# Attention values turned in 32x32 blocks on VectorE, own PSUM banks for queries, keys and values, low part of the heads on GpSimd

## The diff under test

Heads are assigned to rows and columns in another order (`by_head`, and the index into `v_aug`). `turn_values` turns the bank of values in 32x32 blocks, each in its place, on VectorE into SBUF, `divide` divides there, and `turn_heads` turns the divided heads back. `head_rows`, the copy on ScalarE and the second turn on TensorE are gone. ScalarE takes the high part of the heads from SBUF and GpSimd the low part. Queries are now projected into `misc[2]`, keys into `misc[1]` and values into `misc[0]`, and the steps stand in other slots. The loads of the biases for queries and keys are issued by ScalarE instead of SyncE.

```diff
-        heads_t = two(sb, "heads_t", [P, 2, S])
-        inv_sum = sb("inv_sum", [P, 16])
-        heads = sb("heads", [P, ST, D])
+        turned = sb("turned", [P, 2, S // VW, VW])
+        inv_sum = sb("inv_sum", [P, 2, S // VW])
+        heads = sb("heads", [P, 2, S // VW, VW])
+        ot = sb("ot", [P, DC, S])
         ot_hi = sb("ot_hi", [P, DC, S], F32R)
...
-            return ap.rearrange("p a (g c d) -> p a c g d", c=DC, d=HD) if n[1] in "qk" else ap
+            return ap.rearrange("p a (x y d) -> p a y x d", x=4, d=HD) if n[1] in "qk" else ap
...
+                if there(fin):
+                    eng.wait_ge(act_ot, done(fin))
+                    for i in range(DC):
+                        last = g.tensor_tensor(ot_lo[:, i, :], ot[:, i, :], ot_hi[:, i, :].bitcast(F32), ALU.subtract)
+                    last.then_inc(pool_ot, 1)
...
-            def from_values(it, pair):
-                eng.wait_ge(pe_av, G * it + 2 * pair + 2)
-                wait(eng, pe_tr, 2 * (it - 1) + pair + 1)
-                a.activation(heads_t[pair][:, :, :].rearrange("p g s -> p (g s)"), av_bank[:, :], ACT.Copy).then_inc(act_av, 1)
...
+            for n in ("sq", "sk", "cq", "ck"):
+                for i in range(DC):
+                    for half in range(2):
+                        a.dma_start(qk_bias[n][HALF * half:HALF * (half + 1), i:i + 1],
+                                    b_dram[n].rearrange("(x c g d) -> c g x d", x=4, c=DC, d=HD)[i, half],
+                                    allow_slow_non_contiguous=True).then_inc(ld_bias, 16)
+                if n == "sk":
+                    for k in range(2):
+                        halve(k)
...
                     if p == 0:
...
-                        if there(now):
-                            minus_max(now, 1)
+                        if there(norm - 1) and is_cross(norm - 1):
+                            eng.wait_ge(pe_x2t, done_cross(norm - 1))
+                            wait(eng, pe_lg, done_cross(norm - 2))
+                            a.activation(x2t[:, :, :].rearrange("p c t -> p (c t)"), misc[1][:, :], ACT.Copy).then_inc(act_x2t, 1)
+                    if p == 1 and there(now):
+                        minus_max(now, 1)
+                    if p == 2:
+                        if there(proj):
+                            high_part(proj, "q", 2, pe_q, act_q)
                         if there(fin):
-                            from_values(fin, 1)
-                    if p == 2 and there(proj):
-                        high_part(proj, "q", 1, pe_q, act_q)
+                            eng.wait_ge(dve_ot, done(fin))
+                            wait(eng, pe_wo, done(fin - 1))
+                            a.activation(ot_hi[:, :, :], ot[:, :, :], ACT.Copy).then_inc(act_ot, 1)
                     if p == 3 and there(proj):
-                        high_part(proj, "k", 2, pe_k, act_k)
-                    if p == 4:
-                        if there(fin):
-                            eng.wait_ge(pe_ot, done(fin))
-                            wait(eng, pe_wo, done(fin - 1))
-                            a.activation(ot_hi[:, :, :].rearrange("p c t -> p (c t)"), misc[0][:, :], ACT.Copy).then_inc(act_ot, 1)
+                        high_part(proj, "k", 1, pe_k, act_k)
+                    if p == 5:
                         if there(smax):
                             minus_max(smax, 0)
-                    if p == 5:
-                        if there(now):
-                            from_values(now, 0)
                         if there(proj):
...
                             a.activation(v_aug[proj % NSTK][:, :, :, 0:HD].rearrange("p t h d -> p (t h) d"),
-                                         misc[1][:, :].rearrange("p (k d) -> p k d", d=HD), ACT.Copy).then_inc(act_v, 1)
+                                         misc[0][:, :].rearrange("p (k d) -> p k d", d=HD), ACT.Copy).then_inc(act_v, 1)
                     if p == 6 and there(turn):
...
-                        a.activation(xt_hi[:, :, :].rearrange("p c t -> p (c t)"), misc[0][:, :], ACT.Copy).then_inc(act_xt, 1)
-                    if p == 7:
-                        if there(turn) and is_cross(turn):
-                            eng.wait_ge(pe_ct, done_cross(turn))
-                            wait(eng, pe_v, done(proj))
-                            a.activation(ct_hi[:, :, :].rearrange("p c t -> p (c t)"), misc[1][:, :], ACT.Copy).then_inc(act_ct, 1)
...
-            def divide(it, pair):
-                eng.wait_ge(pe_tr, 2 * it + pair + 1)
-                got = (misc[0] if pair else misc[2])[:, :].rearrange("p (k w) -> p k w", w=VW)
-                v.reciprocal(inv_sum[:, :], got[:, :, HD]).then_inc(dve_inv, 1)
-                eng.wait_ge(dve_inv, 2 * it + pair + 1)
-                wait(eng, pe_ot, done(it - 1))
-                v.tensor_tensor(
-                    heads[:, :, pair * P:(pair + 1) * P].rearrange("p t (k d) -> p t k d", d=HD),
-                    got[:, :, 0:HD].rearrange("p (t k) d -> p t k d", t=ST),
-                    inv_sum[:, :].rearrange("p (t k) -> p t k", t=ST).unsqueeze(3).to_broadcast([P, ST, 8, HD]),
-                    ALU.mult).then_inc(dve_tr, 1)
+            def turn_values(it, g):
+                eng.wait_ge(pe_av, G * it + 2 * g + 2)
+                wait(eng, dve_heads, 2 * it + g)
+                v.transpose(turned[:, :, :, :].rearrange("p a b w -> p (a b w)"), av_bank[:, :]).then_inc(dve_turned, 1)
+            def divide(it, g):
+                eng.wait_ge(dve_turned, 2 * it + g + 1)
+                v.reciprocal(inv_sum[:, :, :], turned[:, :, :, HD]).then_inc(dve_inv, 1)
+                eng.wait_ge(dve_inv, 2 * it + g + 1)
+                wait(eng, dve_ot, done(it - 1))
+                v.tensor_tensor(heads[:, :, :, HD * g:HD * (g + 1)].rearrange("p a b d -> p (a b) d"),
+                                turned[:, :, :, 0:HD].rearrange("p a b d -> p (a b) d"),
+                                inv_sum[:, :, :].rearrange("p a b -> p (a b)").unsqueeze(2).to_broadcast([P, 2 * S // VW, HD]),
+                                ALU.mult).then_inc(dve_heads, 1)
+            def turn_heads(it):
+                eng.wait_ge(dve_heads, 2 * it + 2)
+                wait(eng, act_ot, done(it - 1))
+                wait(eng, pool_ot, done(it - 1))
+                v.transpose(ot[:, :, :].rearrange("p c t -> p (c t)"),
+                            heads[:, :, :, :].rearrange("p a b w -> p (a b w)")).then_inc(dve_ot, 1)
...
-                            divide(fin, 0)
-                    if p == 1 and there(norm - 1) and is_cross(norm - 1):
+                            turn_values(fin, 1)
+                    if p == 1 and there(fin):
+                        divide(fin, 1)
+                        turn_heads(fin)
...
-                    if p == 2:
-                        if there(proj):
-                            low_part(proj, "q", 1, act_q, dve_q)
-                        if there(fin):
-                            divide(fin, 1)
                     if p == 3 and there(proj):
-                        low_part(proj, "k", 2, act_k, dve_k)
-                    if p == 4 and there(fin):
-                        eng.wait_ge(act_ot, done(fin))
-                        v.tensor_tensor(ot_lo[:, :, :].rearrange("p c t -> p (c t)"), misc[0][:, :],
-                                        ot_hi[:, :, :].rearrange("p c t -> p (c t)").bitcast(F32), ALU.subtract).then_inc(dve_ot, 1)
-                    if p == 6:
+                        low_part(proj, "q", 2, act_q, dve_q)
+                    if p == 4 and there(proj):
+                        low_part(proj, "k", 1, act_k, dve_k)
+                    if p == 5 and there(now):
+                        turn_values(now, 0)
+                        divide(now, 0)
+                    if p == 6 and there(turn):
...
                                             x_in[fin % NX][:, :, :], ALU.add).then_inc(dve_y, 1)
-                        if there(turn):
-                            eng.wait_ge(act_xt, done(turn))
-                            v.tensor_tensor(xt_lo[:, :, :].rearrange("p c t -> p (c t)"), misc[0][:, :],
-                                            xt_hi[:, :, :].rearrange("p c t -> p (c t)").bitcast(F32), ALU.subtract).then_inc(dve_xt, 1)
-                    if p == 7 and there(turn) and is_cross(turn):
-                        eng.wait_ge(act_ct, done_cross(turn))
-                        v.tensor_tensor(ct_lo[:, :, :].rearrange("p c t -> p (c t)"), misc[1][:, :],
-                                        ct_hi[:, :, :].rearrange("p c t -> p (c t)").bitcast(F32), ALU.subtract).then_inc(dve_ct, 1)
+                        if there(turn) and is_cross(turn):
+                            eng.wait_ge(act_ct, done_cross(turn))
+                            v.tensor_tensor(ct_lo[:, :, :].rearrange("p c t -> p (c t)"), misc[0][:, :],
```

(154 more changed lines are left out.)

37 lines of the change are left out of this document (13 added, 24 removed).

## What the kernel has to compute

```python
def _attn(q_in, k_in, v_in, wq, bq, wk, bk, wv, bv, wo, bo, causal):
    Q = (q_in @ wq + bq).reshape(Bq, Sq, H, HD)
    Kp = (k_in @ wk + bk).reshape(Bq, Sk, H, HD)
    V = (v_in @ wv + bv).reshape(Bq, Sk, H, HD)
    scores = jnp.einsum('bqhd,bkhd->bhqk', Q, Kp) / jnp.sqrt(jnp.float32(HD))
    if causal:
        mask = jnp.tril(jnp.ones((Sq, Sk), bool))
        scores = jnp.where(mask, scores, -jnp.inf)
    a = jax.nn.softmax(scores, axis=-1)
    o = jnp.einsum('bhqk,bkhd->bqhd', a, V).reshape(Bq, Sq, Dm)
    return o @ wo + bo
...
x = _layernorm(x + _attn(x, x, x, sa_wq, ..., True), ln1_g, ln1_b)
x = _layernorm(x + _attn(x, encoder_output, encoder_output, ca_wq, ..., False), ln2_g, ln2_b)
x = _layernorm(x + _moe(x, router_w, router_b, e_w1, e_b1, e_w2, e_b2), ln3_g, ln3_b)
```

## The kernel as it stood

| | before |
|---|---|
| median of 3 runs | 1351.25 us (1348.64 to 1354.85) |
| the profiled execution's own time | 1352.56 us |
| its span | 1350.3 us |
| granted TensorE clock, mean over the span | 0.943 |
| busy: TensorE, VectorE, ScalarE, GpSimd | 1192.5, 939.7, 878.2, 574.7 us |
| TensorE busy from 100 to 360 us (self-attention) | 254.11 of 260 us |
| TensorE busy from 360 to 700 us (cross-attention) | 327.13 of 340 us |
| TensorE busy from 780 to 1300 us (experts) | 481.17 of 520 us |

### One profiled run, no edit

One profiled execution on the slowest core, in us unless ns is written; L12 is line 12 of the kernel. 1 busy time (PEld: TensorE's weight loads), 2 busy tenths in 40 slices (PEclk: granted clock), 3 DMA queues, 4 the chain that ended last, 5 costly groups with the idle time before them and its releaser, 6 DMA issues. The chain is left out here.

```text
span 1350.3 us, 33183 instructions
## 1 busy us (share of the span) xinstructions
PE 1192.5 (88%) x11655; PEld 1014.7 (75%) x11655; DVE 939.7 (70%) x1700; ACT 878.2 (65%) x1724; POOL 574.7 (43%) x801
## 2 busy tenths in 40 slices
PE   4479999999999999999987129999999999999965
PEld 3367777777776777777755028999999999999833
DVE  2346666666777777777773587888888888788636
ACT  2145555555556666666654028999999999899744
POOL 3003434434434334242444262555545555544348
PEclk8689999999999999999998558999999999999978
DMA  4887886887887878878530138777767677767265
GB/s 122 151 164 158 160 164 156 156 161 173 169 169 169 159 166 157 163 163 153 128 62 17 37 118 287 239 242 241 235 222 227 226 240 239 229 228 226 83 205 182
DMA packets 170374, 234.54 MB, mean 174 GB/s; under 512 B 20640, under 2 KB 130720, under 8 KB 170272
## 3 DMA queue, kind: packets, MB, share of 16 engines
q1 hardware_dynamic: 160224, 204.30, 61.2%
q0 software_dynamic: 10048, 28.85, 6.5%
HBM read 175.98 MB, written 56.39 MB: 172 GB/s over the span
## 5 line engine op out<-in xcount | busy, mean ns | idle before, releaser
L443 ACT ACTIVATE probs<-t_bank 128x768 f32<-128x768 f32 (+1 forms) x256 | 235.3, 919 | 248.8 <-PE t_bank L717 144.2
L1417 DVE TENSOR_TENSOR wl<-w_raw,wh 128x512 fp32r<-128x512 f32 x312 | 215.2, 691 | 23.9 <-ACT wh L1383 2.9
L544 DVE TENSOR_REDUCE maxima<-s_bank 128x4 f32<-128x1024 f32 x128 | 156.6, 1223 | 76.3 <-PE s_bank L680 75.3
L548 DVE TENSOR_REDUCE maxima<-s_bank 128x6 f32<-128x768 f32 x128 | 122.5, 957 | 116.6 <-PE s_bank L690 116.2
L1383 ACT ACTIVATE wh<-w_raw 128x512 fp32r<-128x512 f32 x312 | 198.9, 639 | 6.6 <-PEq L978 6.6
L1459 PE MATMUL h_bank<-xh,wh 128*128 128x256 f32 x624 | 180.4, 289 | 1.5 <-DVE xl L1421 1.5
L1459 PE MATMUL h_bank<-xl,wh 128*128 128x256 f32 x624 | 177.2, 284 | 0.0
L1459 PE MATMUL h_bank<-xh,wl 128*128 128x256 f32 x624 | 176.7, 283 | 0.0
L1441 PE MATMUL y_bank<-wh,hl 128*128 128x256 f32 x624 | 176.0, 282 | 0.0
L1441 PE MATMUL y_bank<-wh,hh 128*128 128x256 f32 x624 | 175.5, 281 | 0.5 <-DVE hl L1411 0.5
L1441 PE MATMUL y_bank<-wl,hh 128*128 128x256 f32 x624 | 175.3, 281 | 0.0
(11 more groups left out here) (272 smaller groups left out, 2946.1 us busy)
## 6 DMA issues: line engine op xcount, KB each, us to landing
w_raw<-in_L_xattn_e_w_dram SPq DMA_DIRECT2D x78, 1024.0 KB, 7.6
q_stack<-qk_bounce SPq DMA_DIRECT2D x64, 256.0 KB, 4.5
k_stack<-qk_bounce SPq DMA_DIRECT2D x64, 256.0 KB, 7.4
qk_bounce<-q_hi SPq DMA_DIRECT2D x32, 256.0 KB
qk_bounce<-q_lo SPq DMA_DIRECT2D x32, 256.0 KB
qk_bounce<-k_hi SPq DMA_DIRECT2D x32, 256.0 KB
qk_bounce<-k_lo SPq DMA_DIRECT2D x32, 256.0 KB
q_stack<-qk_bounce SPq DMA_DIRECT2D x64, 128.0 KB, 4.9
```

Of the source, the lines that this page charges most:

```text
L443: a.activation(probs[g % 2][:, 2 * (p % 2):2 * (p % 2) + 2].rearrange("p h a s -> p h (a s)")[:, :, 0:cols], t_bank[:, :].rearrange("p (h ...
L544: v.tensor_reduce(maxima[s][:, :, half, :, i].rearrange("p q c -> p c q"), s_bank[:, :].rearrange("p (c q k) -> p c q k", c=2, q=ST), axis ...
L548: v.tensor_reduce(maxima3[s][:, :, half, :, i].rearrange("p q c -> p c q"), s_bank[:, :].rearrange("p (c n) -> p c n", c=2)[:, :, 0:3 * P] ...
L1417: v.tensor_tensor(piece(wl[near.parity], j), piece(w_raw[near.parity], j), piece(wh[near.parity], j).bitcast(F32), ALU.subtract).then_inc( ...
```

## Measured

Run time went up by 1.6%.

| | before | changed |
|---|---|---|
| median | 1350.84 us (4 runs) | 1372.71 us (1367.79 to 1381.40, 4 runs) |
| ratio to before | | 1.0165, 95% interval 1.0108 to 1.0223 |
| the profiled execution's own time, its span | 1352.56, 1350.3 us | 1373.69, 1371.7 us |
| TensorE busy in the span | 1192.5 us | 1167.9 us |
| granted clock, mean over the span | 0.943 | 0.925 |

What follows compares the result with a forecast made beforehand. TensorE was taken to bound the attention stage. Removed transposes save 63 us, waits in cross-attention give back 16, leaving 47 us off; predicted 1304 us, between 1286 and 1328 us.

Steps and rivals of the forecast that it cites:

- own banks for queries, keys and values: Projections: separate banks take away short waits, counted against new waits in the longer chain to the output projection; no size given.
- the longer chain to the output projection: Ahead of the output projection: new waits, set against the short waits that own banks take away; no size given.
- the twelve transposes: TensorE, attention stage: eight of values and four of divided heads go, 0.165 us each, 1.98 us per item, 63 us over 32.
- The price of the turns: VectorE, three turns of 128x512 per item: 0.69 us each, estimated from a subtract of that size.
- the reason for the loss in cross-attention: Cross items: VectorE slots of 2.6 against 2.4 us make TensorE wait for score banks, giving back about 1 of 2 us.
- That VectorE would have too much to do: Experiments' rival: VectorE, with 20 us more work, holds up the items; changed kernel stays at 1360 us or more; no chance given.
- The way to the other side that was named: VectorE, cross items: turns at twice a subtract's time stretch items to 24 us, kernel about 1360 us; slower overall had 0.04.

## Looking back

### Why the prediction was wrong

**The main cause.** The change was forecast to take 47 us off, and the kernel became 22 us slower, because steps were moved by one slot on the way to a small transfer that TensorE needs at a fixed slot. This transfer, the placement, brings the negated row maxima into the stack of queries, 4 KB at a time, and the scores of slot 4 wait for it. The maxima are made one slot later, which left 5.3 us from their making to their use where there had been 9.2 us. The low parts of queries and keys are also made one slot later, so the 1.5 MB of stack reads that follow from them run later and are still under way when the maxima are placed; behind them a placement took up to 6.4 us from its issue to its landing. TensorE waited 44.1 us for placements from 60 to 700 us, against 12.3 us before, and 37.3 us against 1.1 us after 100 us. With the changed kernel's stack reads halved in bytes and nothing else touched (attention then computes on partly old data) it took 1321.9 us instead of 1372.7 us, while the kernel before with the same halving stayed at 1352.5 us. With the low parts alone put back one slot, and all bytes, it took 1333.8 us. The maxima alone were not put back; that their later slot is the other half of the cause is read from the traces, not shown by a run.

**The step that failed** was the sentence that own banks for queries, keys and values take away short waits, "which I count against new ones in the longer chain to the output projection". The steps that stand in other slots were looked at only for the output projection. The chain from the low part of the keys over the write to the bounce buffer (by which queries and keys are laid out anew), the read of the stacks and the placement of the maxima to the scores in slot 4 was not followed, and its waits stood at nothing in the sum. The profile of before gave signs of it: the DMA engines were busy for 0.80 of the stretch, and TensorE waited 1.1 us at 104.65 us for a placement that landed 5.9 us after its issue.

**The wait cost more than its length.** After a wait of 3.66 us the granted clock was 0.50 for 5 us, with matmuls at 0.41 instead of 0.28 us. Over the span the part of the clock that was not granted, one minus its mean times the span, was 102.9 us against 77.0 us before. TensorE's busy time fell by 24.6 us, and its idle time grew by 46.0 us; the difference, 21.4 us, is what the span grew by. With the low parts put back and the reads halved, which leaves 1.5 us of waits for placements after 100 us, the busy time fell by 41.0 us; the 16.4 us between the two go with 22.7 us more of clock that was not granted (102.9 against 80.2 us). The Trainium skill, page "TensorE: Matmul & The Clock Gate", section "HAM oscillation — how this bites in real kernels", describes the same pattern, waits for a transfer after which the matmuls start at the lower clock, time after time; here the trace agrees, with six of the thirteen windows of 20 us from 100 to 360 us at 0.83 to 0.94, where before all stood at 1.00.

**The saving was there, but the term was too large.** TensorE was the bound, and the twelve transposes counted. The forecast gave them 0.165 us each, their busy time without the overlap among themselves, 1.98 us per item. That busy time also counts moments in which the matmuls beside them run, a likely reason why less went. Eight items in the steady part of each kind, before and in the kernel with the low parts put back and the reads halved, per item:

| | item | TensorE busy | TensorE idle |
|---|---|---|---|
| self-attention, before (115.50 to 277.48 us) | 20.25 us | 19.83 us | 0.42 us |
| self-attention, late placement removed (114.75 to 262.88 us) | 18.52 us | 18.31 us | 0.21 us |
| cross-attention, before (474.52 to 647.61 us) | 21.64 us | 21.02 us | 0.62 us |
| cross-attention, late placement removed (444.94 to 609.50 us) | 20.57 us | 19.71 us | 0.86 us |

So 1.5 and 1.3 us of TensorE's busy time went per item, not 1.98 us, some 45 us over 32 items and not 63 us. The items became 1.7 and 1.1 us shorter. That kernel took 1317.1 us, 35 us less than before, inside the range of the forecast, 1286 to 1328 us, but 13 us above the 1304 us. The items alone would make some 45 us. From 640 to 700 us, the end of its attention stage, the clock was 0.82, against 0.92 before in the stretch that lies as far from the last placement (678 to 738 us), some 6 us by an estimate from these two rows; that this is part of what is missing was not tested.

**The price of the turns was right, the reason for the loss in cross-attention was not.** A turn of 128x512 took 0.71 us, forecast 0.69 us. The forecast had each cross-attention item give back 1 us of 2 us in waits for score banks, and the 1.1 us that was left looks like a hit. It is one by luck: in the table above TensorE's idle time grew by only 0.24 us per item, and most of the difference is the smaller saving. Score banks cost 1.1 us in all of cross-attention in that kernel. What TensorE waited for most there, 10.3 us, was the bank of the first half of the row maxima, which the output projection shares and which ScalarE releases; before, most of its waiting in cross-attention, 8.2 us, was for VectorE's low part of the queries. That VectorE would have too much to do was a rival here, and it fell: VectorE was busy for 987.7 us in the kernel with the low parts put back, 1333.8 us, and for 993.3 us in the changed kernel, 1372.7 us.

**The way to the other side that was named** (turns at twice the price, 1360 us) did not come about. The kernel came out slower by another way, one that no term of the sum held.

### What to carry to other kernels

When a change moves steps between slots, follow each moved step through the transfers that it triggers to the engine that needs them next, and ask what else is on the DMA engines at that moment. Measure the room from the making of the data to its use before and after: here it went from 9.2 to 5.3 us, while a placement of 4 KB transfers behind 1.5 MB of reads needed up to 9.0 us from making to landing. Do not count on another issuing queue to get past the large transfers: with the placement in ScalarE's queue the kernel took 1395.3 us. Move them, or make them smaller. Price a group of matmuls that is taken out by what the engine's busy time per item does, not by the group's own busy time: here 1.98 us became 1.5 and 1.3 us. On an engine that is 97% busy, a repeated wait of a few microseconds costs more than itself (3.66 us of waiting were followed by 5 us at half clock, 2.5 us of work lost by an estimate from the two clocks), so one late transfer per item can eat the whole of a sound saving.

### What the runs showed of the hardware

A placement (two transfers of 4 KB) took 6.3 us to land, both behind 1.5 MB of reads in the same queue and from another engine's queue, and at most 2.9 us right behind reads with half of those bytes. Where TensorE waited for one from 100 to 700 us, it landed 4.1 to 6.5 us after its issue, but for two at 2.9 and 3.6 us.

The division on VectorE took 0.42 us from PSUM in every case before. From SBUF, with two operands there, it took 0.42 us in most cases, but up to 2.14 us. In the changed kernel one of them ran beside GpSimd's addition on SBUF, from the timelines of the two engines:

```profile
194.79 1.42 POOL L382 TENSOR_TENSOR x_in<-x_in,row_so 128x256 f32<-128x256 f32 x2
```

```profile
195.18 1.32 DVE L565 TENSOR_TENSOR heads<-turned,inv_sum 128x256 f32<-128x256 f32 x1
```

It began 0.39 us into the additions (two in this row) and ended 0.29 us after them, at 196.50 against 196.21 us, and took 1.32 us where 0.42 us is usual. This agrees with the page "SBUF — State Buffer" of the Trainium skill, section "Who interferes with whom": a VectorE operation with two SBUF inputs and a GpSimd operation that reads SBUF block each other, whichever starts second. From 100 to 700 us the 56 divisions took 35.6 us instead of 23.7 us at 0.424 us each. With the halved reads 62 of them averaged 0.426 us in the same window, in the same program but for the bytes read, so it is a matter of how the two fall in time; what it cost the kernel was not measured by itself.
